# Routed rows instead of dense experts in a hybrid mixer and FFN kernel

### What is the reference?

```python
logits = xt @ Wr + br                       # 16 experts
w, idx = top_k(softmax(logits), 2)          # then w is normalised to sum 1
comb[t, idx[t]] += w
h = gelu(einsum('td,edh->teh', xt, W1) + b1)   # 128 -> 256
o = einsum('teh,eho->teo', h, W2) + b2         # 256 -> 128
y = xt + einsum('teo,te->to', o, comb)
```

### Which lines change?

Each token's two expert choices get a slot number, counted on chip: the first 128 rows of an expert go to its own tile, further rows to one of seven overflow tiles, whose expert number is also computed on chip and whose weights SyncE loads from DRAM. GpSimd scatters the normed rows into a DRAM array by slot with eight indirect DMAs, SyncE loads the array back in groups of four tiles, TensorE transposes them and computes 23 tiles of 128 rows in plain fp32, ScalarE copies the results out, SyncE stores them, and GpSimd gathers them by slot with eight more indirect DMAs. The bf16 split of the weights at the start is gone. The pace lists are new, and GpSimd's places in the two mixers' step lists are moved: its FIR taps now stand after the fifth step of the delta rule. Shortened:

```diff
-        GLA_PACE = [2, 2, 5, 5, 5, 5, 5, 5, 5, 4, 5, 4, 5, 4]
+        GLA_PACE = [2, 1, 2, 1, 1, 3, 7, 6, 6, 6, 6, 6, 6, 6]
...
+    # GpSimd, moe(b)
+                for _ in range(5):
+                    yield
+                pool.wait_ge(rows_zero, 16)
+                pool.wait_ge(fn.xn_ready, 1)
+                pool.wait_ge(f_slot, 1)
+                for i in range(2 * NT):
+                    pool.indirect_dma_start(xs_dram[:, :], bass.IndirectOffsetOnAxis(slot[:, i:i + 1], 0),
+                                            fn.xn[:, i // 2, :], None).then_inc(d_rows, 16)
+                for _ in range(MOE_STEPS - 7):
+                    yield
+                pool.wait_ge(d_os[0], 16 * ((GROUPS + 1) // 2))
+                pool.wait_ge(d_os[1], 16 * (GROUPS // 2))
+                for i in range(2 * NT):
+                    pool.indirect_dma_start(got[:, i, :], None, os_dram[:, :],
+                                            bass.IndirectOffsetOnAxis(slot[:, i:i + 1], 0)).then_inc(d_got, 16)
...
+    # SyncE, experts()
+                sp.wait_ge(d_rows, 16 * 2 * NT)
+                load(0)
+                load(1)
+                sp.wait_ge(f_ej, 1)
+                for j in range(DYN):
+                    e = sp.value_load(ej[0:1, j:j + 1], min_val=0, max_val=E - 1)
+                    sp.dma_start(WD1[:, j, :], w1[bass.ds(e, 1), :, :].rearrange("e d h -> d (e h)")).then_inc(d_wts, 16)
+                    sp.dma_start(WD2[:, j, :, :], ...).then_inc(d_wts, 16)
...
     # TensorE, moe(b)
-                            pe.matmul(o, W1h[:, e, c], xh[:, :], start=True, stop=False)
-                            pe.matmul(o, W1h[:, e, c], xl[:, :], start=False, stop=False)
-                            pe.matmul(o, W1l[:, e, c], xh[:, :], start=False, stop=True).then_inc(f_up, 1)
...
+                            mm = pe.matmul(tile(FH[1], t % 2 * HH + m), W1t[:, m * P:(m + 1) * P],
+                                           xsT[:, t // TG % 2, t % TG, :], start=True, stop=True)
...
+                        for m in range(HH):
+                            mm = pe.matmul(tile(FY, t % TG), h[:, t // 2 % 2, t % 2, m, :], W2t[:, m, :],
+                                           start=m == 0, stop=m == HH - 1)
...
     # VectorE, moe(b)
+                step(dve.scalar_tensor_tensor(place[:, :, :], iota_e[:, :].unsqueeze(1).broadcast_to([P, NT, E]),
+                                              float(P), prefix, ALU.mult, ALU.add))
...
+                step(dve.tensor_reduce(slotf[:, :], ohx[:, :, :], AX, ALU.add))
+                settle()
+                dve.tensor_copy(slot[:, :], slotf[:, :]).then_inc(f_slot, 1)
...
+                dve.wait_ge(d_got, 16 * 2 * NT)
+                for k in range(2):
+                    for t in range(NT):
+                        ins = dve.scalar_tensor_tensor(xt(b, t) if k else acc[:, t, :], got[:, 2 * t + k, :],
+                                                       wab[:, t, k:k + 1], acc[:, t, :], ALU.mult, ALU.add)
...
+    # end of a turn, GpSimd only
+                eng.dma_reset(range(d_rows.num, d_rows.num + 1))
+                eng.dma_reset(range(d_got.num, d_got.num + 1))
```

More of the change, by code:

```diff
@@ L163, in hybrid_kernel @@
         topi = sb("topi", [P, NT, 8], U32)
-        topf = sb("topf", [P, NT, 8])
-        gap, th, wa, wb = (sb(n, [P, NT]) for n in ("gap", "th", "wa", "wb"))
-        comb, comb2 = sb("comb", [P, NT, E]), sb("comb2", [P, NT, E])
-        cT = sb("cT", [E, N])
-        h = sb("h", [P, 2, HH, N])
+        topf = sb("topf", [P, 2 * NT])
+        gap, th = sb("gap", [P, NT]), sb("th", [P, NT])
+        wab = sb("wab", [P, NT, 2])
+        oh, ohx = sb("oh", [P, 2 * NT, E]), sb("ohx", [P, 2 * NT, E])
+        sel = sb("sel", [P, NT, E], BF16)
+        comb = sb("comb", [P, NT, E])
+        cT = sb("cT", [E, N])
+        over, incl, exc = sb("over", [P, E]), sb("incl", [P, E]), sb("exc", [P, E])
+        far, place = sb("far", [P, NT, E]), sb("place", [P, NT, E])
+        slotf, slot = sb("slotf", [P, 2 * NT]), sb("slot", [P, 2 * NT], U32)
+        upto = sb("upto", [P, DYN, E])
+        ejf, ej = sb("ejf", [P, DYN]), sb("ej", [P, DYN], I32)
+        bpick = sb("bpick", [P, DYN, HH, E])
+        b1d = sb("b1d", [P, DYN, HH])
+        xs = sb("xs", [P, 2, TG, P])
+        got = xs[:, :, :, :].rearrange("p a t d -> p (a t) d")
+        xsT = sb("xsT", [P, 2, TG, P])
+        h = sb("h", [P, 2, 2, HH, P])
+        os = sb("os", [P, 2, TG, P])
         used[0] = 0
@@ L186, in hybrid_kernel @@
         BOFF, X32 = sb("BOFF", [P, NG, CH]), sb("X32", [P, NG, CH])
[L187 to L192, removed]
+        fsT, flT = (us[:, i * NG // 2:(i + 1) * NG // 2, :].rearrange("p g c -> p (g c)").rearrange(
+            "p (t d) -> p t d", d=P) for i in range(2))
         U, Wt = cut([P, NT, P]), cut([P, NT, P])
@@ L272, in hybrid_kernel, with expert_order, expert_weights @@
         ELIM_STEPS = 5
-        GLA_PACE = [2, 2, 5, 5, 5, 5, 5, 5, 5, 4, 5, 4, 5, 4]
[L275 to L280, removed]
+        GLA_PACE = [2, 1, 2, 1, 1, 3, 7, 6, 6, 6, 6, 6, 6, 6]
+        DELTA_PACE = ([2, 1, 1, 0, 2]
+                      + [0, 0, 0, 0]
+                      + [0, 0, 2, 3, 3]
+                      + [3, 3, 3, 3]
+                      + [1, 1, 1, 1, 1, 1, 1, 1, 1, 1, 1, 1, 1, 1, 1, 1, 1, 1, 1, 1, 1, 1, 1, 1, 1, 1, 1, 1, 1, 1, 1, 1]
+                      + [1, 1, 1, 1, 1, 1, 1, 1, 1, 1])
         FOLD_STEPS = TAPS + 2
         FOLD_PACE = [0] * 3 + [1] * 11
+        def expert_order():
+            for t in range(TG * GROUPS + 4):
+                pair, second = t // 2, t % 2
+                if t == 0:
+                    yield "turn", 0
+                    yield "turned", 0
+                if t < TILES:
+                    yield "up", t
+                if second and pair % 2 == 0 and pair // 2 + 1 < GROUPS:
+                    yield "turn", pair // 2 + 1
+                    yield "turned", pair // 2 + 1
+                if second and pair:
+                    for d in (t - 3, t - 2):
+                        if d < TILES:
+                            yield "down", d
+        def expert_weights(t):
+            if t < E:
+                return W1[:, t, :], W2[:, t, :, :], b1c[:, t * HH:(t + 1) * HH]
+            return WD1[:, t - E, :], WD2[:, t - E, :, :], b1d[:, t - E, :]
         def turn(moe, mixer, pace, norm, late=False, steps=MOE_STEPS):
@@ L383, in store, with tiles_of, experts, load @@
                 sp.dma_start(out_dram[:, bass.ds(b * NT, NT), :], X[:, bass.ds(b * NT, NT), :]).then_inc(stored, 16)
-            for parity in (0, 1, 0):
+            def tiles_of(g):
+                return min(TG, TILES - TG * g)
+            def experts():
+                def load(g):
+                    n = tiles_of(g)
+                    sp.dma_start(xs[:, g % 2, 0:n, :],
+                                 xs_dram[TG * g * P:(TG * g + n) * P, :].rearrange("(t p) d -> p t d", p=P)
+                                 ).then_inc(d_xs[g], 16)
+                def keep(g):
+                    n = tiles_of(g)
+                    sp.wait_ge(f_os, g + 1)
+                    sp.dma_start(os_dram[TG * g * P:(TG * g + n) * P, :].rearrange("(t p) d -> p t d", p=P),
+                                 os[:, g % 2, 0:n, :]).then_inc(d_os[g % 2], 16)
+                sp.wait_ge(d_rows, 16 * 2 * NT)
[5 more added lines that the diff above has]
+                    sp.dma_start(WD1[:, j, :], w1[bass.ds(e, 1), :, :].rearrange("e d h -> d (e h)")).then_inc(d_wts, 16)
+                    sp.dma_start(WD2[:, j, :, :],
+                                 w2[bass.ds(e, 1), :, :].rearrange("e (m p) n -> p (e m) n", p=P)).then_inc(d_wts, 16)
+                for g in range(2, GROUPS):
+                    sp.wait_ge(f_sT, g - 1)
+                    load(g)
+                    if g >= 4:
+                        keep(g - 4)
+                for g in range(GROUPS - 4, GROUPS):
+                    keep(g)
+            for parity in (0, 1):
                 clear(parity)
+            experts()
+            clear(0)
             with sp.Fori(0, NB - 2) as i:
+                experts()
                 clear(1)
+                experts()
                 store(i)
                 clear(0)
+            experts()
             clear(1)
+            experts()
             store(NB - 2)
             clear(0)
+            experts()
             store(NB - 1)
@@ L466, in moe @@
                 rstd(fn)
-                for _ in range(MOE_STEPS):
+                for _ in range(5):
                     yield
+                pool.wait_ge(rows_zero, 16)
[12 more added lines that the diff above has]
+                yield
+                yield
             def gla(b, first=False):
@@ L472, in gla @@
                     delta_constants()
-                for _ in range(len(GLA_PACE) - 1):
+                for _ in range(4):
                     yield
@@ L480, in gla @@
```

(121 more changed lines are left out.)

194 lines of the change are left out of this document (90 added, 104 removed).

### What did one profiled run look like?

How to read it: one execution, slowest core, us unless ns; L and a number is a source line. 1 busy time by engine, 2 the same in 40 slices (tenths; PEclk the granted TensorE clock), 3 DMA queues, 4 the chain that set the end, 5 groups by cost and what they waited for, 6 DMA issues and landing times.

```text
span 1100.5 us, 19010 instructions
## 1 busy us (share of the span) xinstructions
PE 839.0 (76%) x7817; PEld 601.6 (55%) x7898; DVE 541.3 (49%) x1783; ACT 324.5 (29%) x538; POOL 281.9 (26%) x256
## 2 busy tenths in 40 slices
PE   2464896786895598587898579778789578898697
PEld 1442675465563376465656357646656456555475
DVE  2436343477335643248635544447833458634333
ACT  1414332233131433132213333323313123313132
POOL 4401000199001100049601010009900129700100
PEclk9556899789996699878998679988999679999599
DMA  8000000000000000000000000000000000000000
GB/s 233 2 1 0 1 2 1 0 2 2 1 1 1 0 1 1 12 1 1 3 1 1 1 1 1 1 10 1 3 1 1 0 1 1 3 1 2 10 1 11
DMA packets 13433, 8.75 MB, mean 8 GB/s; under 512 B 2993, under 2 KB 12833, under 8 KB 13345
## 3 DMA queue, kind: packets, MB, share of 16 engines
q1 hardware_dynamic: 9184, 5.41, 1.8%
q10 hardware_dynamic: 4160, 2.10, 0.8%
HBM read 6.45 MB, written 1.05 MB: 7 GB/s over the span
## 4 chain that ended last, share of the span: by engine, by line
PE 51%; DVE 17%; issue 16%; POOL 6%; ACT 6%; SPq 2%; POOLq 1%; DVEq 0%; ACTq 0%
PE bank L805 16%; PE bank L905 5%; PE bank L782 3%; DVE acc L1180 3%; PE bank L783 3%; POOL scratch L510 3%; PE bank L967 2%; PE bank L781 2%; ACT h L570 2%; PE bank L752 2%; PE bank L976 2%; PE bank L946 2%; PE bank L993 2%; POOL scratch L507 2%; PE bank L851 1%
## 5 line engine op out<-in xcount | busy, mean ns | idle before, releaser
L805 PE MATMUL bank<-W,h 128*128 128x128 f32 x2048 | 284.2, 293 | 51.9 <-DVE acc L1180 45.9
L805 PEld LDWEIGHTS bank<-W,h 128*128 128x128 f32 x2048 | 264.1, 204 | 97.0 <-issue 78.9
L570 ACT ACTIVATE h<-bank,b1c 128x512 f32<-128x512 f32 x256 | 172.4, 687 | 395.6 <-PE bank L783 389.6
L1180 DVE SCALAR_TENSOR_TENSOR acc<-bank,comb,acc 128x128 f32<-128x128 f32 x480 | 134.8, 343 | 128.2 <-PE bank L805 127.8
L455 POOL TENSOR_TENSOR ssr<-ss,mhalf 128x8 f32<-128x8 f32 (+1 forms) x8 | 18.2, 2276 | 437.1 <-DVE ss L1112 437.1
L510 POOL TENSOR_TENSOR scratch<-scratch 128x512 f32<-128x512 f32 x88 | 117.6, 1336 | 7.3
L782 PE MATMUL bank<-xl,W1h 128*128 128x512 bf16 x249 | 101.9, 409 | 7.2 <-issue 5.0
L783 PE MATMUL bank<-xh,W1l 128*128 128x512 bf16 x253 | 102.1, 404 | 0.4
L781 PE MATMUL bank<-xh,W1h 128*128 128x512 bf16 x185 | 77.5, 419 | 0.2
L905 PE MATMUL bank<-WC,xT 128*128 128x384 f32 x128 | 62.1, 645 | 11.0 <-issue 6.0
L507 POOL TENSOR_SCALAR scratch<-vT,firl 128x512 f32<-128x512 f32 x80 | 64.8, 810 | 0.0
(11 more groups left out here) (251 smaller groups left out, 1122.8 us busy)
## 6 DMA issues: line engine op xcount, KB each, us to landing
W<-in_L_ffn_W ACTq DMA_DIRECT2D x4, 512.0 KB, 10.9
h<-in_L_ffn_W SPq DMA_DIRECT2D x1, 1024.0 KB, 5.4
TT<-in_L_ffn_W SPq DMA_DIRECT2D x1, 1024.0 KB, 7.6
out<-X SPq DMA_DIRECT2D x4, 256.0 KB, 2.3
Wf<-in_L_attn_b_W_fuse SPq DMA_DIRECT2D x1, 512.0 KB, 3.8
Wq<-in_L_attn_a_Wq SPq DMA_DIRECT2D x1, 64.0 KB, 8.9
Wk<-in_L_attn_a_Wk SPq DMA_DIRECT2D x1, 64.0 KB, 6.1
Wv<-in_L_attn_a_Wv SPq DMA_DIRECT2D x1, 64.0 KB, 6.1
```

Of the source, the lines that this page charges most:

```text
L570: act.activation(h[:, e % 2, m, :], FH[m][:, :], ACT.Gelu, bias=b1c[:, e * HH + m:e * HH + m + 1]).then_inc(f_h, 1)
L805: mm = pe.matmul(tile(FY, t), tile(h[:, d % 2, m, :], t), W2[:, d, m, :], start=m == 0, stop=m == HH - 1)
L1180: ins = dve.scalar_tensor_tensor(acc[:, t, :] if d < E - 1 else xt(b, t), tile(FY, t), comb[:, t, d:d + 1], acc[:, t, :], ALU.mult, ALU.add)
```

### What were the times without the change?

| | |
|---|---|
| median of 3 runs | 1108.39 us (1102.06 to 1108.69) |
| profiled execution | 1101.93 us, its span 1100.5 us |
| TensorE matmul busy | 839.0 us, 76% |
| VectorE busy | 541.3 us, 49% |
| ScalarE busy | 324.5 us, 29% |
| GpSimd busy | 281.9 us, 26% |
| chain that ended last | TensorE 51%, VectorE 17%, issue 16%, GpSimd 6%, ScalarE 6% |

### Faster or slower?

The kernel now needs 1.6% more time.

The routed kernel took 1122.05 us (median of 4 runs, 1121.76 to 1127.78), the kernel before 1107.14 us beside it: a ratio of 1.0155, 95% interval 1.0108 to 1.0202. It is slower by 1.5%, where 1015 us was forecast.

The account below looks back on a forecast made before the run. TensorE was taken to set most of a turn's length before, the mixers' own chains and the round trip after. Turn and startup savings, 1108 - 110, gave about 1000 us; the clock takes some 15 back: 1015 us, range 920 to 1130.

Parts of the forecast that it names:

- 340: All eight FFN calls: removing the dense experts saves 42 us a call, 340 us in all, if TensorE were all.
- Delta turns from 150 to about 132 us: Four turns beside the delta rule: each falls from 150 to about 132 us with additions included, -72 us together.
- The scatters delay the taps, the gathers the last power.: GpSimd's queue: scatters delay the FIR taps, gathers the last power; 21 us a call for both, plus about 10 of landings.
- The 1.3 us of the prediction: GpSimd's estimated time for each indirect transfer, 1.3 us, giving 21 us a call for scatters and gathers.
- GLA turns from 113 to about 98, three of them: Three turns beside the GLA mixer: each falls from 113 to about 98 us, -45 us together.
- The last turn +12: Last turn, FFN alone: 35 us routing and scatter, 30 tiles, 18 gather and sum; 12 us longer in all.
- Startup -5: Kernel start: without the bf16 weight split it gets 5 us shorter.
- The clock takes some 15 us back: TensorE's clock over the whole kernel: with TensorE idler it takes back some 15 us of the gain.
- An indirect transfer holds GpSimd 2.5 us: Rival: 2.5 us instead of 1.3 adds 19 us to each call, and the clock drops: 1150 us; slower by over 1%: 0.19.

### Why was the prediction wrong?

**The main cause.** Two things together. First, the sixteen indirect DMAs of each FFN call, which GpSimd issues one by one in its queue, cost 81 us: with their bytes moved by plain DMAs from SyncE the routed kernel takes 1041.09 us against 1122.05 (54 us for the gathers, 27 for the scatters; each of the two kernels with plain transfers was run once). The landing is not what got faster: 2.3 and 2.5 us for an indirect one of 64 KB, 2.6 and 3.1 for a plain one of 256 KB; it is GpSimd's 10 us per row of eight. Second, without them the routed kernel is only 66 us faster than the kernel before (1107.36), so they use up the gain and 15 us more. The gain was that small because TensorE's FFN work did not set the length of most turns: the dense kernel with its expert matmuls alone cut from about 74 us a call to the routed size took 1059.09, 48 us less, not 340; with the experts' work cut to almost nothing on all engines it still took 970.47.

**"Delta turns from 150 to about 132 us": the step that failed.** The prediction took 18 us off each of the four turns that run beside the delta rule, all additions included, -72 us; measured +20.2 (622.1 to 642.3, turns taken from one FFN norm to the next). It rested on TensorE being busy 120 of 151 us. But a busy engine was read as a limiting one. With the experts almost gone a delta turn still took 145 us; with their matmuls lightened it shrank from 155.5 by 4.8. Its stages are convolutions and norms (some 30 us), an elimination and FIR taps in which VectorE is 90 to 97% and GpSimd over 95% busy for 30 us at a stretch (together 40 to 50), a scan of 16 dependent steps (39 to 48 on average) and a gated tail (32 to 39). TensorE's expert matmuls mostly filled the gaps of these. A figure of 132 us for a turn with all additions in it lay below what the mixer was measured to take nearly alone.

**"The scatters delay the taps, the gathers the last power."** Right, and right in the size of one: 0.96 us busy and 0.30 between two, 1.26 us. The 1.3 us of the prediction had no row behind it; it was a guess that came out. What was missed is how little the taps had to spare: they ended 11.6 us before the scan's seventh step needed them. The scatters put them back by 9.3 us, and the scan, with TensorE relieved, came to that step 7.2 us earlier in the turn, so it stalled 5.7 us; the granted clock fell in the stall, and the whole scan took 47.6 us against 41.6. With the scatters made plain too, the scan took 39.4 at a clock of 1.00, and a delta turn was 5.7 us shorter. With the gathers made plain it was 5.1 shorter, where the power had waited 6.1 (596.2 to 602.3). These costs were written down, but subtracted from a gain that was not there: with no indirect transfer at all, the routed delta turns are 5.7 us shorter than before ((622.1 - 599.2) / 4), not 18.

**"GLA turns from 113 to about 98, three of them": too large.** Of -45 for the turns beside the GLA mixer -13.2 was measured (315.9 to 302.7), 4.4 each, and the start was 105, not 113: the stretches were cut by eye. Here the FFN's own round trip ends last. With plain gathers the turns take 92, 8.6 less: in the kernel after, only GpSimd's gathers and the DMAs ran for 10 us.

**"The last turn +12": right in the sum** (73.0 to 84.1), where two misses cancel. Routing and scatter, then a load, the tiles, a store and the gathers stand in series there. From the FFN norm's power on, the first transpose of rows came after 26 us (35 forecast for routing and scatter), the first gather 41 us later (30 forecast for the tiles), and gathers and sum took 16 (18 forecast). It is also the one turn in which the lightened matmuls gave much in the dense kernel (15.5 us).

**"Startup -5": wrong and small** (+1.6).

**"The clock takes some 15 us back": the direction holds, the size is open.** The mean granted clock fell from 0.862 to 0.736, in stretches to 0.50, which is the lower of its two levels, 1.2 GHz. It fell as far in the lightened dense kernel (0.721), where one fp32 matmul instruction of the down projection rose from 139 to 197 ns of busy time, most of it with the clock. This is a part of why the relief was worth so little. The Trainium skill, "TensorE: Matmul & The Clock Gate", section "Part 1: The HAM clock gate (the "warmup" mystery)", describes a clock that is set by how busy the engine has been recently. The traces agree in the direction: 0.50 in the 10 us of a GLA turn in which TensorE does nothing, and a mean of 0.862, 0.721 and 0.610 for the three dense kernels in order of lighter load. The mean busy share alone does not give the clock: the routed kernel had 0.736 at 60%, the lightened dense one 0.721 at 67%. How much of the time the clock costs was not isolated: fillers in the idle times of the routed kernel brought the clock to 0.790 and the time to 1133.61, 11.6 us more; fillers before the scan of the lightened dense kernel shortened the scan from 44.8 to 40.2 us on average, started it 2.6 us later, and brought the whole to 1055.95 (1049.30 to 1063.24), 47 us below the kernel before where it was 48 without them.

**"An indirect transfer holds GpSimd 2.5 us", the way to the slow side: not what happened.** The kernel was slower although an indirect transfer held it for 1.26 us, so this rival named the right engine with the wrong price. The landing of the indirect transfers was ordinary: 2.3 us for a scatter, 2.5 for a gather, from issue. The Trainium skill, "DMA: Bandwidth & Descriptors", section "Anatomy of one DMA — SWDGE (gpsimd) path", gives a fixed 2.0 us plus the bytes' time, about 2.15 us for 64 KB by its fit, an estimate; the trace agrees to within 0.4 us. What counts here is how long GpSimd is held: eight in a row are 10 us in which nothing else of GpSimd's queue can start.

### What carries over to other kernels?

A high busy share says that an engine has work, not that the work sets the end; where two streams are interleaved, cut the suspected one to token size, or at least follow the chain of the other through the turn, before its engine time is counted as gain. Work moved to a nearly idle engine is not free if that engine also serves short, waited-for steps in order: look for how long each of them had to spare (here 11.6 us for the taps and nothing for the powers), and remember that the stream which you relieve comes to its waits earlier. Eight indirect transfers in a row ahead of such a step are dear; the rest of the round trip through DRAM, with plain transfers, still left the delta turns 5.7 us shorter than before. Whether another place for the scatters and gathers in GpSimd's order would win some of the 81 us back was not run, nor were the new pace lists tried apart from the routing.

### What did the runs show of the hardware that was not expected?

Taking work from TensorE made the rest of its work slower: with the expert matmuls lightened the scan of the delta rule took 44.0 to 46.6 us instead of 41.6, at a granted clock of 0.50 to 0.53 in its first half instead of 1.00. With filler matmuls ahead of it its time followed the clock of that half from turn to turn: 44.3 us at 0.50, 41.8 at 0.64, 38.8 at 0.89, 36.1 at 1.00. One fp32 matmul instruction of the dense down projection took 123 ns of busy time in stretches at a clock of 0.97 or more and 224 in those at 0.55 or less. An indirect DMA of 128 rows of 512 bytes held GpSimd for 0.96 us, plus 0.30 to the next, whether it gathered or scattered.
